# Interleaving VectorE's steps of neighbouring chunks in the first edge pass of a graph layer

### What does this kernel compute?

```python
sj = xs[idx_j]                       # scalar part of the source row, 128 wide
vj = xv[idx_j]                       # vector part, 128 x 3
u = r_ij / jnp.linalg.norm(r_ij, axis=-1, keepdims=True)
Yv = Y1_SCALE * u
o0a = sj * Y0
o0b = jnp.einsum('efi,ei->ef', vj, Yv) / np.sqrt(3.0)     # the dot of three steps
s2 = jnp.stack([o0a, o0b], axis=-1).reshape(e, 2 * F)
ova = sj[:, :, None] * Yv[:, None, :]                     # the three copies, scaled by u
ovb = vj * Y0
v2 = jnp.stack([ova, ovb], axis=2)
...
m_s = s2 * W[:, :2 * F]
m_v = (v2.reshape(e, 2 * F, 3) * W[:, 2 * F:4 * F, None]).reshape(e, 6 * F)
...
agg = jax.ops.segment_sum(x_ij, idx_i, num_segments=n)
```

### What does the change do?

VectorE's loop is turned round: in chunk c it does the third dot step of c, the second dot step of c + 1, the filter product of c, the scalar products of c + 1, then the one-hot matrix of c + 2 (even c) and the kept product of c. No instruction directly follows the one whose result it needs. ScalarE does the three copies of c first and then, for c + 2, the distance for the one-hot matrix, the scaling of the dot and the rest of the one-hot matrix. Sizes and buffers stay as they are.

```diff
--- before.py
+++ after.py
@@ -855,15 +855,16 @@
             distance = key_distance(1)
             dot_first(0)
             one_hot(1, distance)
+            dot_first(1)
             for c in range(CH):
-                if c + 1 < CH:
-                    dot_first(c + 1)
-                if c % 2 and c + 2 < CH:
-                    distance = key_distance(c + 2)
                 act.wait_ge(S("t_done"), c + 1)
                 for i in range(3):
                     ins = act.activation(M[:, c % 3, 1 + i, :], M[:, c % 3, 6, :], ACT.Copy, scale=unit(c, i))
                 ins.then_inc(S("tu_done"), 1)
+                if c % 2 and c + 2 < CH:
+                    distance = key_distance(c + 2)
+                if c + 2 < CH:
+                    dot_first(c + 2)
                 if c % 2 and c + 2 < CH:
                     one_hot(c + 2, distance)
 
@@ -1307,28 +1308,42 @@
                 dve.tensor_tensor(out=vector_kept(c), in0=xg[:, c % XR, 2:4, :],
                                   in1=filters(c)[:, 1, 1:2, :].to_broadcast([P, 2, C]), op=ALU.mult).then_inc(S("read_done"), 1)
 
+            def second_product(c):
+
+                x = xg[:, c % XR, :, :]
+                dve.wait_ge(*x_landed(c))
+                dve.wait_ge(S("dot_a"), c + 1)
+                dve.scalar_tensor_tensor(out=M[:, c % 3, 4, :], in0=x[:, 2, :], scalar=unit(c, 1), in1=M[:, c % 3, 4, :],
+                                         op0=ALU.mult, op1=ALU.add).then_inc(S("dot"), 1)
+
+            def scalar_messages(c):
+
+                if c >= 3:
+                    dve.wait_ge(S("agg1_mm"), c - 2)
+                dve.tensor_tensor(out=M[:, c % 3, 0:7:6, :], in0=filters(c)[:, 0, :, :],
+                                  in1=xg[:, c % XR, 0:1, :].to_broadcast([P, 2, C]), op=ALU.mult).then_inc(S("t_done"), 1)
+
+            dve.wait_ge(*w_landed(0))
+            one_hot(0, w_buf(0)[:, 0:1])
+            second_product(0)
+            scalar_messages(0)
             for c in range(CH):
-                W = filters(c)
                 x = xg[:, c % XR, :, :]
                 m = M[:, c % 3, :, :]
-                u = [unit(c, i) for i in range(3)]
-                dve.wait_ge(*x_landed(c))
-                if c >= 3:
-                    dve.wait_ge(S("agg1_mm"), c - 2)
-                dve.tensor_tensor(out=m[:, 0:7:6, :], in0=W[:, 0, :, :], in1=x[:, 0:1, :].to_broadcast([P, 2, C]), op=ALU.mult
-                                  ).then_inc(S("t_done"), 1)
-                dve.wait_ge(S("dot_a"), c + 1)
-                dve.scalar_tensor_tensor(out=m[:, 4, :], in0=x[:, 2, :], scalar=u[1], in1=m[:, 4, :],
+                dve.wait_ge(S("t_done"), c + 1)
+                dve.scalar_tensor_tensor(out=x[:, 0, :], in0=x[:, 3, :], scalar=unit(c, 2), in1=m[:, 4, :],
                                          op0=ALU.mult, op1=ALU.add).then_inc(S("dot"), 1)
-                if c:
-                    keep_vectors(c - 1)
-                dve.wait_ge(S("dot"), 2 * c + 1)
-                dve.scalar_tensor_tensor(out=x[:, 0, :], in0=x[:, 3, :], scalar=u[2], in1=m[:, 4, :],
-                                         op0=ALU.mult, op1=ALU.add).then_inc(S("dot"), 1)
-                if c % 2 == 0:
-                    one_hot(c, w_buf(c)[:, 0:1])
+                if c + 1 < CH:
+                    second_product(c + 1)
                 dve.wait_ge(S("dot"), 2 * c + 2)
-                dve.tensor_tensor(out=m[:, 4:6, :], in0=W[:, 1, :, :], in1=x[:, 0:2, :], op=ALU.mult).then_inc(S("m_done"), 1)
+                dve.tensor_tensor(out=m[:, 4:6, :], in0=filters(c)[:, 1, :, :], in1=x[:, 0:2, :], op=ALU.mult).then_inc(S("m_done"), 1)
+                if c + 1 < CH:
+                    scalar_messages(c + 1)
+                if c % 2 == 0 and c + 2 < CH:
+                    dve.wait_ge(*w_landed(c + 2))
+                    one_hot(c + 2, w_buf(c + 2)[:, 0:1])
+                if c < CH - 1:
+                    keep_vectors(c)
 
             keep_vectors(CH - 1)
             dve.wait_ge(S("agg1_closed"), 1)
```

### What does the profiler show before the change?

How to read it: one execution, slowest core, us unless ns; L and a number is a source line. 1 busy time by engine, 2 the same in 40 slices (tenths; PEclk the granted TensorE clock), 3 DMA queues, 4 the chain that set the end, 5 groups by cost and what they waited for, 6 DMA issues and landing times.

```text
span 827.2 us, 9991 instructions
## 1 busy us (share of the span) xinstructions
PE 696.0 (84%) x2807; PEld 401.3 (49%) x2807; DVE 554.1 (67%) x1498; ACT 327.5 (40%) x790; POOL 452.4 (55%) x480
## 2 busy tenths in 40 slices
PE   0199788898899889999887999999567878788996
PEld 0166443454555435555445776444323433344885
DVE  6933742678877568899589432343179989898654
ACT  0122762576677640000042112000057878786021
POOL 6777775777777017777765771522155566562000
PEclk9999989899999989999998999999879999999999
DMA  8300892565569767966698993826299888842001
GB/s 267 111 5 4 307 320 65 180 168 158 151 194 353 237 247 226 370 189 184 215 357 288 343 384 131 288 82 228 91 341 346 298 285 288 159 155 63 1 1 63
DMA packets 87304, 168.44 MB, mean 204 GB/s; under 512 B 26028, under 2 KB 29542, under 8 KB 86000
## 3 DMA queue, kind: packets, MB, share of 16 engines
q1 hardware_dynamic: 57504, 96.69, 34.7%
q0 software_dynamic: 26096, 69.23, 26.2%
q10 hardware_dynamic: 3650, 1.87, 0.8%
HBM read 106.68 MB, written 61.07 MB: 203 GB/s over the span
## 4 chain that ended last, share of the span: by engine, by line
PE 50%; POOL 15%; DVE 10%; issue 9%; ACT 8%; DMA 8%; ACTq 0%; DVEq 0%; POOLq 0%
POOL slots_dram L612 10%; PE PS L1596 9%; PE PS L1618 8%; PE PS L1558 8%; PE PS L1404 6%; PE PS L1661 4%; DMA ARENA<-x_table,BIG 4%; POOL ARENA L658 3%; PE PS L1648 2%; PE PS L1401 2%; ACT ARENA L865 1%; DMA ARENA<-x_table,H 1%; PE PS L1486 1%; PE PS L1483 1%; DMA ARENA<-x_table,HN 1%
## 5 line engine op out<-in xcount | busy, mean ns | idle before, releaser
L1648 PE MATMUL PS<-ARENA,O 128*128 128x512 f32 x168 | 96.3, 656 | 37.7 <-ACT ARENA L865 37.7
L624 POOL DMA_INDIRECT logit<-s_table,gidx x88 | 83.7, 951 | 30.9 <-issue 26.5
L1558 PE MATMUL PS<-ARENA,O 128*128 128x512 f32 x176 | 97.9, 649 | 2.7 <-DVE ARENA L1217 2.7
L1404 PE MATMUL PS<-wf,WO 128*125 128x512 f32 x160 | 86.2, 642 | 13.8 <-DVE WO L993 7.0
L612 POOL DMA_INDIRECT slots_dram<-BIG,pos x80 | 78.6, 983 | 28.6 <-issue 24.1
L634 POOL DMA_INDIRECT ARENA<-v_table,gidx x48 | 51.6, 1075 | 52.6 <-DVE ARENA L1217 41.1
L1145 DVE TENSOR_REDUCE MAXIMA<-PS 128x8 f32<-128x1024 f32 x44 | 53.8, 1223 | 29.9 <-PE PS L1486 29.6
L658 POOL DMA_INDIRECT ARENA<-x_table,BIG x49 | 54.0, 1101 | 33.9 <-issue 23.0
L1596 PE MATMUL PS<-BIG 128*128 128x320 f32 x256 | 70.8, 440 | 1.6 <-ACT BIG L808 1.6
L1618 PE MATMUL PS<-BIG,ARENA 128*128 128x512 f32 x160 | 70.3, 593 | 0.9 <-ACT ARENA L817 0.9
L1596 PEld LDWEIGHTS PS<-BIG 128*128 128x128 f32 x256 | 49.6, 194 | 22.7 <-ACT BIG L808 2.0
(11 more groups left out here) (339 smaller groups left out, 1514.7 us busy)
## 6 DMA issues: line engine op xcount, KB each, us to landing
BIG<-slots_dram SPq DMA_DIRECT2D x49, 259.0 KB, 4.4
w_table<-WP SPq DMA_DIRECT2D x41, 256.0 KB, 2.3
w_table<-BIG SPq DMA_DIRECT2D x39, 256.0 KB, 2.8
BIG<-in_L_gnn_W_dram SPq DMA_DIRECT2D x16, 256.0 KB
ARENA<-w_table SPq DMA_DIRECT2D x16, 256.0 KB, 4.9
s_table<-ARENA SPq DMA_DIRECT2D x3, 1280.0 KB
WP<-w_table SPq DMA_DIRECT2D x15, 256.0 KB, 5.2
s_table<-ARENA SPq DMA_DIRECT2D x3, 1220.0 KB
```

The lines of the kernel that those rows point to most:

```text
L624: pool.indirect_dma_start(out=logit[:, c, :], out_offset=None, in_=s_table[:, :], in_offset=bass.IndirectOffsetOnAxis(ap=gidx[:, 2, c:c + ...
L1404: ins = pe.matmul(bank[0:EP, :], hid[g % 2][:, j * EP:(j + 1) * EP], wf2[:, :], start=True, stop=True)
L1558: pe.matmul(PS[:, ds(tile, 1), :].rearrange("p a n -> p (a n)"), O[:, m, :], msgs[:, m, :], start=False, stop=False)
L1648: pe.matmul(scatter_bank(tile), O[:, c % 4, :], M[:, c % 3, 0:4, :].rearrange("p m f -> p (m f)"), start=False, stop=False)
```

### How fast was the old version?

| | before |
|---|---|
| median of 3 runs | 827.19 us (826.06 to 830.53) |
| the profiled execution | 828.98 us, span 827.2 us |
| TensorE busy | 696.0 us, 84% |
| VectorE busy | 554.1 us, 67% |
| ScalarE busy | 327.5 us, 40% |
| GpSimd busy | 452.4 us, 55% |
| TensorE's idle time before L1648, ended by ScalarE's copies (L865) | 37.7 us |
| DMA in the slices of the pass (20.7 us each), from 600 us on | 341, 346, 298, 285, 288, 159, 155, 63 GB/s |

### What did the forecast say?

Three nearly tied limits of about 1.70 us a chunk were taken to bound the pass: VectorE's instructions, three message slots, six gathered-row slots. Plus 5.4, plus 0.5, minus 1.1 gave net plus 4.8 us: 831.5 us, range 823.5 to 838.

### What happened to the run time?

Run time went up by 1.0%.

The changed kernel takes 834.86 us (median of 4 runs, 834.41 to 837.39) against 826.62 us for the kernel before (4 runs, 822.95 to 830.53): 8.2 us more by the medians; the ratio estimated from all runs is 1.0105 (95% interval 1.0054 to 1.0156). The profiled executions took 834.42 us (span 832.7) and 828.98 us (span 827.2).

The account below looks back on a forecast made before the run.

Parts of the forecast that it names:

- the ring's added length: Layer 1's first edge pass: landing to kept product takes 1.40 us, 0.70 more; 0.17 a chunk wherever landing limits.
- head: First 17 chunks of the pass, where transfers are saturated: plus 0.5 us.
- heavy transfers: About 45 chunks of the pass: plus 0.12 us each, since part of 0.17 hides; plus 5.4 us together.
- tail: Last 22 chunks of the pass, 155 GB/s and no wait for rows: minus 0.05 us each, minus 1.1 together.
- The way out that I had named: In the pass, landings shorten as the rate falls, or have unseen slack; VectorE's saving then wins, at 823.5 us.
- the premise: In the first 17 chunks of the pass transfers are saturated; the change adds only 0.5 us there.
- The hole that was filled: VectorE, odd chunks: last product starts 0.38 us after the one before, instead of 0.27; filling saves 4.6 us at most.
- three limits nearly tied: In the pass, VectorE's instructions, three message slots and six gathered-row slots each limit at about 1.70 us a chunk.

### Why was the prediction right in its direction, and what was off in its size?

**The main cause.** The change makes each slot of gathered rows come free later after a landing. The slots are a ring: a kept product on VectorE frees one, GpSimd gathers into it, and the landing lets VectorE go on to the next kept product. A landing is counted for two chunks together, so with six slots this ring closes over four chunks. The change puts the second dot step, which needs ScalarE's scaling of the newly landed row, ahead of two products of VectorE, and VectorE's instructions start in the order of the program: while the dot step waits, the two products and the kept product behind it wait too. In every landing that ScalarE waited for (19 before, 33 after, the first of the pass aside) the kept product started 0.70 to 0.72 us after the scaling in the kernel before, and 1.44 to 1.73 us after it in the changed one. Around one such landing a turn of the ring took 7.28 us, and 6.63 around one in the kernel before. The proof is the ring's size: with eight slots in place of six the changed kernel took 813.6 us instead of 834.9, and the old order with eight slots 815.9. The loss of 8.2 us is there with six slots and gone with eight, though both orders, and the three slots in which messages wait for TensorE, are the same.

**Which part of the change does it.** VectorE's order alone took 835.0 us, ScalarE's alone 826.5, against 827.3 for the kernel before in the same comparison. With the second dot step alone put back behind the two products, the changed kernel took 828.2 us against 826.2 in its own comparison. So about 6 of the 8 us come from the place of this one step. The other 2 are at the edge of the noise; some 1.3 of them stand at the end of the pass, where that run's order makes VectorE itself slower: its filter product directly follows the step on whose result it waits in every chunk. That ScalarE scales "two chunks ahead" changes nothing: written out, its scalings and copies follow one another as they did before.

**The step that was right: the ring's added length.** I had put 0.70 us more between a landing and the kept product, by adding the scaling (0.45 us with its signal), the dot step (0.27) and two products (0.34 each). The trace shows 0.77 us more in the landing compared, and 0.74 in the median of all that ScalarE waited for.

**The terms of the sum.** I had forecast plus 4.8 us (831.5 us, which is 4.3 above the 827.19 known then). The medians say plus 8.2, and the interval of the ratio runs from about 4.5 to 12.9 us, so the forecast stands near the lower end of what was measured. The pass lost 8.0 us in the traces. By the starts of the kept products, counted from the first gather:

| chunks | forecast, us | measured, us |
|---|---|---|
| 0 to 16 (head) | +0.5 | +1.9 (39.95 to 41.87) |
| 17 to 62 (heavy transfers) | +5.4 | +6.2 (85.87 to 92.03) |
| 63 to 82 (tail) | -1.1 | -0.1 (33.83 to 33.78) |

The main term, the heavy stretch, was nearly right: 0.13 us a chunk where I had forecast 0.12. That had luck in it: 0.70 us in a ring of four chunks is 0.17 a chunk, and how much of it would hide I had guessed. The way out that I had named, shorter landings at the lower rate, hardly came: in the heavy stretch the second gather of a pair landed 4.95 us after it began, in the mean, and 5.06 us in the kernel before.

The tail was the term that failed. I had forecast no wait for rows there and a saving of 1.1 us. The saving came at first (16.4 us instead of 16.9 for ten chunks), and was lost in the next ten (17.3 instead of 16.9), where the ring caught up: ScalarE stood 1.5 us before a landing at 756 us, and the old order had no such wait in its last 20 chunks.

In the head the premise failed, and the size stays open. I had called its transfers saturated (391 to 395 GB/s from 610 to 630 us in the kernel before), and took it that the ring would hardly matter there. But with eight slots the old order reached the kept product of chunk 16 after 36.9 us instead of 39.9, and the changed one after 37.2 instead of 41.9, at the same 389 to 394 GB/s. The loads of filters run ahead through 32 slots and share the transfers with the gathers, and more slots give the gathers a larger share: of the 7.8 to 7.9 MB moved from 610 to 630 us, 2.6 were gathered rows in the kernel before, 3.2 in the old order with eight slots, and 3.0 in the new. How much of the 1.9 us the change costs is not shown: with ScalarE's order alone, which cost no time, these chunks took 41.2 us, and there as in the changed kernel the pass had begun earlier (593.33 and 594.63 us, against 596.88). In the traces the kept product of chunk 16 started at 636.83 us before and at 636.50 us after.

**The chances.** I gave 0.48 to slower and 0.30 to the same. The kernel is slower, by 1%, clear of the noise; but if only 2% or more is to count as slower, it is the same, and my whole range up to 838 us (1.3%) was too.

**The hole that was filled.** It exists and is worth nearly what I said, where nothing else limits. I had said at most 4.6 us, by starting VectorE's filter product 0.11 us earlier in every second chunk. With eight slots, the 26 chunks from 56 to 82 took 44.0 us in the old order and 42.8 in the new, 1.69 and 1.65 us a chunk. Over 84 chunks that would be 3.9 us; the pass was 2.0 us shorter.

**What I did not ask.** Six slots cost the kernel before 11.4 us (827.3 against 815.9 us). I had called three limits nearly tied at 1.70 us a chunk (VectorE's instructions, the three message slots, the six slots of gathered rows), from four chunks where they are. Over the whole pass the last was the one that limited: between the 17th and the 63rd kept product the old order took 1.87 us a chunk with six slots (85.9 us for 46) and 1.70 with eight (78.0 us).

**Landing times.** In the changed kernel's trace, the gathers of 256 KB that ScalarE waited for landed 4.1 to 5.4 us after GpSimd began them where the loads of filters ran beside them (landings from 638 to 708 us, 272 GB/s in all), and 3.5 to 3.6 us after in the tail (landings from 731 to 752 us, 147 GB/s). The Trainium skill, "DMA: Bandwidth & Descriptors", section "Latency and other measured facts", says that the fixed cost of a transfer is mostly a round trip to memory and gets smaller with a lighter load of the device memory. The trace agrees in that landings are shorter at the lower rate; which part of a landing got shorter no run here shows. The same page's section "Anatomy of one DMA — SWDGE (gpsimd) path" gives 2.0 us plus the bytes at 436 GB/s, which would be an estimated 2.6 us here; from the end of GpSimd's instruction of about 1.1 us the tail shows 2.3 to 2.7 us.

### What carries over to other kernels?

Before steps are interleaved to fill a hole on one engine, follow every ring that this engine closes: count what now stands between the arrival that a step waits for and the release that the next transfer waits for, and multiply by the turns. A step that waits for fresh data belongs behind the work that needs none of it, and behind the release of the oldest slot, if the ring is short. When an engine waits for landings again and again (ScalarE 20 times in 84 chunks here), the ring's depth is the first thing to change: two slots more were worth 11 us here, where the reorder could at best give about 4.

### What did the runs show that I had not expected?

From 635 to 690 us the DMA engines showed a busy share of 0.86 at 269 GB/s in the changed kernel, and of 0.96 at 333 GB/s with eight slots. A high share beside waits for landings did not mean that the transfers could go no faster. And the depth of one ring decides how two streams of transfers share the same rate: with two slots more the gathers took more of it, also where the sum stayed at some 390 GB/s.
